# Cross-attention of a three-part decoder layer: all similarities of a tile in one burst, all value products in another, four PSUM banks in one ring

### What does this kernel compute?

```python
x = x + linear_attention(layernorm(x))      # 16 heads of 32
x = x + cross_attention(layernorm(x), ctx)  # 16 heads of 64
x = x + ffn(layernorm(x))                   # FP6 block-quantised activations and weight

def cross_attention(x, context):
    xn = layer_norm(x, g_norm)
    q, (k, v) = xn @ Wq, split(context @ Wkv)
    q, k = l2norm(q) * q_scale, l2norm(k) * k_scale
    sim = einsum('bhid,bhjd->bhij', q, k) * 8.0
    attn = softmax(sim)
    out = einsum('bhij,bhjd->bhid', attn, v) @ Wout
    return layer_norm(out, g_out)
```

### What was edited?

The rings `sim` and `av` become one ring, `heads`, of four banks, with the order sim0 to sim3, av0, av1. TensorE computes the similarities of all 16 heads right after the transposes of `xd`, both halves of the output projection without a transpose between, and the value products of all heads between the two halves of the query projection. The ring of the transposes has its items in another order, with the normalised input (`xt`) last. ScalarE and VectorE get new orders: the maxima of all groups come before the first reciprocal, the two copies of the value products and the two of the query transposes stand together, and the copy of `xt` follows them. In the steps written out, the low parts of the feed-forward weight are all made in step 3. GpSimd keeps its order. Not shown below: `sim.` and `av.` become `heads.` wherever they stand, some local names change, and `banks` takes a number of banks.

```diff
@@ -1003,19 +1003,19 @@
 
         tr = Ring(banks("b_tr"), sem("b_tr_full"), [
-            ("xd", LF, xdt_lo_done, 1, 1), ("pt0", LA, pt_done, 4, 1), ("pt1", LA, pt_done, 4, 2), ("qt0", LT, qt_done, 2, 1),
-            ("xt", LX, xt_lo_done, 1, 1), ("pt2", LA, pt_done, 4, 3), ("pt3", LA, pt_done, 4, 4), ("qt1", LT, qt_done, 2, 2)])
+            ("xd", LF, xdt_lo_done, 1, 1), ("pt0", LA, pt_done, 4, 1), ("pt1", LA, pt_done, 4, 2), ("pt2", LA, pt_done, 4, 3),
+            ("pt3", LA, pt_done, 4, 4), ("qt0", LT, qt_done, 2, 1), ("qt1", LT, qt_done, 2, 2), ("xt", LX, xt_lo_done, 1, 1)])
         proj = Ring(banks("b_proj"), sem("b_proj_full"), [
             ("out", LO, o_norm_done, 1, 1), ("ffn", LF, y_done, 1, 1), ("q0", LQ, q_raw_done, 2, 1), ("q1", LQ, q_raw_done, 2, 2)])
-        sim = Ring(banks("b_sim"), sem("b_sim_full"), [(f"sim{g}", LS, exp_done, 16, 4 * g + 4) for g in range(4)])
-        av = Ring(banks("b_av"), sem("b_av_full"), [(f"av{j}", LA, ot_lo_done, 2, j + 1) for j in range(2)])
+        heads = Ring(banks("b_heads", 4), sem("b_heads_full"), [(f"sim{g}", LS, exp_done, 16, 4 * g + 4) for g in range(4)] + [
+            (f"av{j}", LA, ot_lo_done, 2, j + 1) for j in range(2)])
         dve_passed, pool_passed = sem("b_dve_passed"), sem("b_pool_passed")
         def wq_raw(k):
             return stage[:, k // 2, INNER * (k % 2):INNER * (k % 2 + 1)]
-        wf_banks = sim.banks + av.banks
+        wf_banks = heads.banks
         block = ctx.enter_context(nc.Block())
...
@@ -1196,40 +1196,40 @@
                         act.wait_ge(proj.full, proj.filled(t - 1, "ffn"))
                     act.activation(xdt_hi[:], tr.bank(t, "xd")[:].rearrange("p (k c) -> p k c", k=KT), ACT.Copy).then_inc(xdt_hi_done, 1)
                 exponentials(s - LS, 0)
+                exponentials(s - LS, 1)
                 probs_t(s - LA, 0)
-                exponentials(s - LS, 1)
                 probs_t(s - LA, 1)
                 t = s - LA
                 if t.exists() and t.chunk == 0:
                     act.wait_ge(v_loaded, t.batch(16, 16))
                     if t.after(1):
-                        act.wait_ge(av.full, av.filled(t - 1, "av1"))
+                        act.wait_ge(heads.full, heads.filled(t - 1, "av1"))
                     for j in range(2):
                         act.activation(v_own[0:KEYS, 8 * j:8 * j + 8], v_stage[0:KEYS, 512 * j:512 * j + 512].rearrange("p (h c) -> p h c", c=D2),
                                        ACT.Copy).then_inc(v_own_done, 1)
-                query_t(s - LT, 0)
-                out_t(s - LA, 0)
-                t = s - LX
-                if t.exists():
-                    act.wait_ge(tr.full, tr.filled(t, "xt"))
-                    if t.after(2):
-                        act.wait_ge(proj.full, proj.filled(t - 2, "q1"))
-                    act.activation(xt_hi[:, t.pair], tr.bank(t, "xt")[:].rearrange("p (k c) -> p k c", k=KT), ACT.Copy).then_inc(xt_hi_done, 1)
                 exponentials(s - LS, 2)
-                query(s - LQ, 0)
                 probs_t(s - LA, 2)
                 probs_t(s - LA, 3)
+                exponentials(s - LS, 3)
                 t = s - LS + 1
                 if t.exists() and t.chunk == 0:
                     act.wait_ge(k_loaded, t.batch(16, 16))
                     if t.after(1):
-                        act.wait_ge(sim.full, sim.filled(t - 1, "sim3"))
+                        act.wait_ge(heads.full, heads.filled(t - 1, "sim3"))
                     for j in range(2):
                         act.activation(kt[:, 4 * j:4 * j + 4], kt_stage[:, 4 * j:4 * j + 4], ACT.Copy).then_inc(kt_done, 1)
-                exponentials(s - LS, 3)
+                query(s - LQ, 0)
+                out_t(s - LA, 0)
+                out_t(s - LA, 1)
+                query_t(s - LT, 0)
                 query_t(s - LT, 1)
+                t = s - LX
+                if t.exists():
+                    act.wait_ge(tr.full, tr.filled(t, "xt"))
+                    if t.after(2):
+                        act.wait_ge(proj.full, proj.filled(t - 2, "q1"))
+                    act.activation(xt_hi[:, t.pair], tr.bank(t, "xt")[:].rearrange("p (k c) -> p k c", k=KT), ACT.Copy).then_inc(xt_hi_done, 1)
                 query(s - LQ, 1)
-                out_t(s - LA, 1)
                 if s.base is None and s.off in (1, 2):
                     wout_high(s.off - 1)
                 if s.base is None and s.off == 3:
...
@@ -1346,6 +1346,13 @@
                 if t.exists():
                     dve.wait_ge(xdt_hi_done, t.count(1, 1))
                     dve.tensor_tensor(xdt_lo[:], tr.bank(t, "xd")[:].rearrange("p (k c) -> p k c", k=KT), xdt_hi[:].bitcast(F32), ALU.subtract).then_inc(xdt_lo_done, 1)
+                largest(s - LS, 1)
+                t = s - LU
+                if t.exists():
+                    dve.wait_ge(x2_done, t.count(1, 1))
+                    dve.bn_stats(stats[:, 2], x2[:, t.pair]).then_inc(f_stats_done, 1)
+                    wait_apart(dve, f_stats_done, t.count(1, 1), dve_passed)
+                    dve.bn_aggr(f_moments[:], stats[:, 2]).then_inc(f_moments_done, 1)
                 t = s
                 if t.exists():
                     p = t.pair
...
@@ -1353,14 +1360,9 @@
                     dve.bn_stats(stats[:, 0], x_in[:, p]).then_inc(stats_done, 1)
                     wait_apart(dve, stats_done, t.count(1, 1), dve_passed)
                     dve.bn_aggr(moments[:, p], stats[:, 0]).then_inc(moments_done, 1)
+                largest(s - LS, 2)
+                largest(s - LS, 3)
                 reciprocals(s - LS, 0)
-                largest(s - LS, 1)
-                t = s - LU
-                if t.exists():
-                    dve.wait_ge(x2_done, t.count(1, 1))
-                    dve.bn_stats(stats[:, 2], x2[:, t.pair]).then_inc(f_stats_done, 1)
-                    wait_apart(dve, f_stats_done, t.count(1, 1), dve_passed)
-                    dve.bn_aggr(f_moments[:], stats[:, 2]).then_inc(f_moments_done, 1)
                 reciprocals(s - LS, 1)
                 t = s - LO
                 if t.exists():
...
@@ -1370,6 +1372,10 @@
                     dve.bn_aggr(o_moments[:], stats[:, 1]).then_inc(o_moments_done, 1)
                 if s.base is None:
                     weights(s.off)
+                t = s - LU
+                if t.exists():
+                    dve.wait_ge(f_rstd_done, t.count(1, 1))
+                    dve.tensor_scalar(f_norm[:], x2[:, t.pair], f_moments[:, 0:1], f_rstd[:], ALU.subtract, ALU.mult).then_inc(f_norm_done, 1)
                 t = s
                 if t.exists():
                     p = t.pair
...
@@ -1383,46 +1389,40 @@
                     if t.after(1):
                         dve.wait_ge(x2_done, t.count(1))
                     dve.tensor_scalar(o_norm[:], proj.bank(t, "out")[:], o_moments[:, 0:1], o_rstd[:], ALU.subtract, ALU.mult).then_inc(o_norm_done, 1)
-                t = s - LU
-                if t.exists():
-                    dve.wait_ge(f_rstd_done, t.count(1, 1))
-                    dve.tensor_scalar(f_norm[:], x2[:, t.pair], f_moments[:, 0:1], f_rstd[:], ALU.subtract, ALU.mult).then_inc(f_norm_done, 1)
-                t = s - LF
-                if t.exists():
-                    dve.wait_ge(proj.full, proj.filled(t, "ffn"))
-                    dve.wait_ge(x2_bias_done, t.count(1, 1))
-                    if t.after(2):
-                        dve.wait_ge(stored[t.pair], t.halves(16))
-                    dve.tensor_tensor(y_out[:, t.pair], proj.bank(t, "ffn")[:], x2_bias[:, t.pair], ALU.add).then_inc(y_done, 1)
-                out_low(s - LA, 0)
-                largest(s - LS, 2)
-                t = s - LX
-                if t.exists():
-                    dve.wait_ge(xt_hi_done, t.count(1, 1))
-                    dve.tensor_tensor(xt_lo[:, t.pair], tr.bank(t, "xt")[:].rearrange("p (k c) -> p k c", k=KT),
-                                      xt_hi[:, t.pair].bitcast(F32), ALU.subtract).then_inc(xt_lo_done, 1)
+                reciprocals(s - LS, 2)
                 t = s - LU
                 if t.exists():
                     dve.wait_ge(f_norm_done, t.count(1, 1))
                     if t.after(1):
                         dve.wait_ge(xd_done, t.count(1))
                     quantise(f_norm[:], f_q8[:], f_scale, lambda m: t.count(4, 16 + m), f_q8_done)
-                reciprocals(s - LS, 2)
+                t = s - LF
+                if t.exists():
+                    dve.wait_ge(proj.full, proj.filled(t, "ffn"))
+                    dve.wait_ge(x2_bias_done, t.count(1, 1))
+                    if t.after(2):
+                        dve.wait_ge(stored[t.pair], t.halves(16))
+                    dve.tensor_tensor(y_out[:, t.pair], proj.bank(t, "ffn")[:], x2_bias[:, t.pair], ALU.add).then_inc(y_done, 1)
+                reciprocals(s - LS, 3)
                 squares(s - LQ, 0)
-                largest(s - LS, 3)
```

(126 more changed lines are left out.)

12 lines of the change are left out of this document (2 added, 10 removed).

### Where does the old version spend its time?

One profiled execution on the slowest core, in us unless ns is written; L12 is line 12 of the kernel. 1 busy time (PEld: TensorE's weight loads), 2 busy tenths in 40 slices (PEclk: granted clock), 3 DMA queues, 4 the chain that ended last, 5 costly groups with the idle time before them and its releaser, 6 DMA issues. The chain is left out here.

```text
span 2983.0 us, 59565 instructions
## 1 busy us (share of the span) xinstructions
PE 2861.5 (96%) x19856; PEld 2404.5 (81%) x19856; DVE 1749.3 (59%) x3562; ACT 1385.2 (46%) x3699; POOL 1293.1 (43%) x1628
## 2 busy tenths in 40 slices
PE   8988999999999999999669999999999999999997
PEld 6867888888888888888558888888888888888875
DVE  3434444444444444444456777777777777777764
ACT  3322222222222222222156666666667667666662
POOL 3442111111111111111247677676676676676663
PEclk9998999999999999999879999999999999999998
DMA  4432111111111111110311111111011111111100
GB/s 139 129 114 75 43 43 37 39 42 42 42 42 42 42 42 42 42 42 32 98 35 46 33 46 56 45 48 52 32 51 50 45 53 47 32 56 45 45 29 22
DMA packets 78846, 151.99 MB, mean 51 GB/s; under 512 B 16656, under 2 KB 16656, under 8 KB 78256
## 3 DMA queue, kind: packets, MB, share of 16 engines
q1 hardware_dynamic: 78768, 150.98, 16.1%
HBM read 101.47 MB, written 49.48 MB: 51 GB/s over the span
## 5 line engine op out<-in xcount | busy, mean ns | idle before, releaser
L1251 ACT ACTIVATE stage<-b_sim,b_shift,b_q_inv 128x121 f32<-128x121 f32 x1024 | 449.7, 450 | 233.1 <-DVE b_shift L1431 231.3
L366 POOL TENSOR_TENSOR a_kv_prev<-a_kv_sum,a_own_head 128x264 f32<-128x264 f32 x96 | 70.9, 758 | 698.8 <-DVE a_kv_sum L469 465.3
L1132 POOL TENSOR_TENSOR stage<-stage,b_inv 128x484 f32<-128x484 f32 x256 | 255.5, 998 | 167.6 <-DVE b_inv L1440 167.6
L574 PE MATMUL a_attb<-a_v_own,a_att 128*128 128x132 f32 x2048 | 264.4, 276 | 0.0
L574 PEld LDWEIGHTS a_attb<-a_v_own,a_att 128*128 128x128 f32 x2048 | 247.6, 190 | 1.3
L189 PE MATMUL b_proj<-b_wo_hi,b_ot_hi 128*128 128x512 f32 x512 | 214.9, 420 | 0.0
L189 PE MATMUL b_proj<-b_wq_hi,b_xt_hi 128*128 128x512 f32 x512 | 213.8, 418 | 0.0
L1251 ACT ACTIVATION_READ_ACCUMULATOR stage<-b_sim,b_shift,b_q_inv 128x1 f32 x1024 | 203.6, 199 | 0.0
L189 PE MATMUL b_proj<-b_wq_lo,b_xt_hi 128*128 128x512 f32 x512 | 202.9, 396 | 0.0
L189 PE MATMUL b_proj<-b_wq_hi,b_xt_lo 128*128 128x512 f32 x512 | 202.8, 396 | 0.0
L189 PE MATMUL b_proj<-b_wo_hi,b_ot_lo 128*128 128x512 f32 x512 | 202.3, 395 | 0.0
(11 more groups left out here) (199 smaller groups left out, 7702.1 us busy)
## 6 DMA issues: line engine op xcount, KB each, us to landing
a_x_in<-in_x SPq DMA_DIRECT2D x64, 256.0 KB, 2.6
a_x_res<-in_x SPq DMA_DIRECT2D x64, 256.0 KB, 2.6
x_scratch<-a_x_out SPq DMA_DIRECT2D x64, 256.0 KB, 2.0
b_x_in<-x_scratch SPq DMA_DIRECT2D x64, 256.0 KB, 2.6
b_x_res<-x_scratch SPq DMA_DIRECT2D x64, 256.0 KB, 2.7
out<-b_y_out SPq DMA_DIRECT2D x64, 256.0 KB, 2.0
keys_scratch<-c_kt SPq DMA_DIRECT2D x16, 488.0 KB, 6.2
b_kt_stage<-keys_scratch SPq DMA_DIRECT2D x16, 488.0 KB, 3.9
```

Source lines behind the costliest of these rows:

```text
L366: pool.tensor_tensor(kv_prev[:, 2 * j:2 * j + 2].rearrange("p g (h c) -> p g h c", h=HG), kv_sum[:, j].rearrange("p g (h c) -> p g h c", h ...
L574: last = pe.matmul(out, att[:, h, g, :], v_block(t.pair, g, h), start=(h == 0 and t.chunk == 0), stop=(h == HG - 1))
L1132: pool.tensor_tensor(prob[:, t.pair, heads, 0:KEYS], prob[:, t.pair, heads, 0:KEYS], inv[:, t.pair, heads].unsqueeze(2).broadcast_to([P, 4 ...
L1251: act.activation(prob[:, t.pair, n, 0:KEYS], sim.bank(t, f"sim{g}")[:, (n - 4 * g) * KPAD:(n - 4 * g) * KPAD + KEYS], ACT.Exp, bias=shift[ ...
```

### What were the times without the change?

| what | value |
|---|---|
| time, median of 3 (lowest, highest) | 2985.15 us (2981.95, 2987.29) |
| profiled execution: its own time | 2984.8 us |
| profiled execution: span | 2983.0 us |
| mean granted clock of TensorE | 0.982 |
| busy over the span: PE, PEld | 96%, 81% |
| busy over the span: DVE, ACT, POOL | 59%, 46%, 43% |

### Faster or slower?

Slower: a run takes 4.3% more time than it did.

| what | before | after |
|---|---|---|
| time, median of 4 (lowest, highest) | 2985.82 us (2981.95, 2987.29) | 3114.1 us (3111.86, 3114.96) |
| ratio, 95% interval | | 1.0431 (1.0412 to 1.0449) |
| profiled span | 2983.0 us | 3113.1 us |
| mean granted clock of TensorE | 0.982 | 0.978 |

What follows compares the result with a forecast made beforehand. The prediction took TensorE to bound the kernel where the change acts. From about 2985 us it took 30 us for seams and added 16 us for new waits, about 2971 us; it forecast 2972 us, range 2942 to 3012 us.

Steps and rivals of the forecast that it cites:

- TensorE bounds the kernel, and only seams and waits can move: Steady cross-attention: TensorE busy 398.32 of 400 us; all products stay, so only seams between its groups and short waits shrink.
- The bursts save 0.4 to 0.5 us a tile in seams: TensorE's group entries: one fewer into value products and similarities, one output-projection cut and a late wait gone; some 30 us.
- The late fourth exponentials hold the similarities in the kernel before: Seam into the similarities, about 0.37 us: partly a wait for the fourth group of exponentials of the tile before.
- The query transpose copy comes about 0.5 us late: ScalarE's first query transpose copy, behind exponentials and other copies, comes about 0.5 us after TensorE is ready.
- The first query projection comes close to a wait for VectorE's normalised output: VectorE's projection bank release, with first reciprocals behind all four maxima, comes close to the first query projection.
- Both waits cost 0.25 us a tile, or 0.8 at the worst: New TensorE waits: 0.25 us a tile, 16 us; at worst 0.8 us, ending near 3006 us; chance of slower 0.32.

### Why was the prediction wrong?

The prediction forecast 2972 us, slightly faster, in 2942 to 3012 us; measured were 3114.1 us. The main cause of the slowdown is a chain of waits from TensorE to ScalarE and back to TensorE. The value products were moved between the two halves of the query projection, and the transposes of the old raw queries (the result of that projection, which ScalarE copies out of PSUM) behind them. ScalarE has to copy the new first query half into the one buffer that those transposes still read. It stood about 1.8 us there each tile, with the two value copies and the query transpose copies behind it in its order, and TensorE then idled 1.81 us at the transposes of the normalised input, whose bank the query transpose copy frees. With a second buffer for the raw queries and nothing else, the kernel took 3008.23 us instead of 3114.1.

- *TensorE bounds the kernel, and only seams and waits can move.* Right. In the kernel before it is busy 398.32 of 400 us.
- *The bursts save 0.4 to 0.5 us a tile in seams.* Right in kind, too small in size. At full clock a tile of the changed kernel takes 24.22 us, of which about 2.11 us are lost at the long wait (0.79 us of transposes taking 2.90) and 0.6 us at the short one, which leaves 21.5 us. Tiles without the short wait give the same: 23.6 us less 2.11 with the input's statistics put back early in VectorE's order, and 22.2 us less 0.72 with the second buffer besides, 21.5 us both. Against the 22.28 us before, some 0.8 us are saved, the late wait of the next point included. Of this the rows give 0.20 for the similarities (1.09 twice before, 1.98 in one burst), 0.16 for the value products (1.03 twice, 1.90), 0.27 for the query transposes, which no longer run into value products (0.53 twice, 0.79 for eight unstopped), and 0.21 at the entry into the similarities; some 0.1 is lost where the value products now follow a projection (0.33 us from its last matmul to them, where its matmuls are 0.23 apart). The Trainium skill, "TensorEngine Tiling (Array Packing)", section Key Properties, says that a change of the tiling mode drains TensorE. The trace agrees: four transposes took 0.36 us before a full-array projection and 0.53 before 64-column products.
- *The late fourth exponentials hold the similarities in the kernel before.* In part. The price of this entry was read from one tile. Over 35 tiles the four transposes ahead of the similarities took 0.59 to 1.02 us before, 0.74 in the mean, and 0.53 in every tile of the changed kernel. The wait that the records show comes to 3.3 us in 800 us, 0.09 us a tile; how the rest of the 0.21 us divides between waiting and seam is open.
- *The query transpose copy comes about 0.5 us late.* This step failed. The place was right and the size was not: 1.81 us idle, 2.11 us lost. The prediction laid ScalarE's work end to end behind the probability copies and took both query copies to be free to run. It left out that the raw copy waits for the transposes of the tile before. These began 5.7 us ahead of the last matmul of the first query projection before (2209.35 against 2215.05 us), and 2.2 us behind it after (2209.24 against 2207.01 us). It is a wait that the diff does not show, as its line is unchanged; only what it waits for moved. With the two value copies moved behind the first query transpose copy and one buffer kept, the idle was 0.83 us and the time 3034.58 us: the order counts, but less than the buffer (0.42 us idle).
- *The first query projection comes close to a wait for VectorE's normalised output.* It did wait, 0.52 us a tile in the mean. The cause lay further back than the reciprocals behind the four maxima, which the prediction named: VectorE takes the input's statistics behind the second group's maxima and the feed-forward statistics, and GpSimd's chain of small operations starts late and delivers the reciprocal root late. With those statistics put back early, and the reciprocals left where they were, the wait was 0.07 us and the time 3066.84 us.
- *Both waits cost 0.25 us a tile, or 0.8 at the worst.* This term was too small by a factor of more than ten. They cost 2.11 and about 0.77 us in the mean (0.52 us idle, and some 0.25 us that the records hide), and the clock came on top. It was no term of the sum: behind the long wait, six to eight projection matmuls came 0.43 us apart instead of 0.23 in 7 of 31 tiles, with a granted clock of 0.50 between 2213.40 and 2215.40 us, and from 2000 to 2800 us the stretches of 200 us show 0.98 to 0.99. Such a tile took about 1.55 us more (25.84 us, where its like took 24.27), which is 0.35 us a tile in the mean. The Trainium skill, "TensorE: Matmul & The Clock Gate", Part 1, says that the clock takes only the two levels 4/8 and 8/8, half and full rate. The trace agrees: 0.43 and 0.23 us, with a granted clock of 0.50 and 1.00, and nothing steady between.

The terms close the account: -0.78 for seams and the wait of the kernel before, +2.11 and +0.77 for the two waits and +0.35 for the clock make +2.45 us a tile, and 24.74 - 22.28 = 2.46 us was measured. With both waits cut down together, the kernel took 2970.98 us, 0.9966 (0.9954 to 0.9977) of the time before. That this lies about 1 us from the 2972 us forecast is chance: it is another kernel, its steady part is no faster than before (22.35 us a tile in the mean against 22.28), and its gain is in the run-out, 82.8 against 97.3 us. What was not tried is a kernel with neither wait left at all; so whether the 0.8 us a tile can be had stays open.

### What carries over to other kernels?

When an operation moves in one engine's order, list every wait that names it, and above all the waits for an old reader of a single buffer: they stand on unchanged lines, and a late reader holds all that its waiter has queued behind. Where two engines wait for each other within a step, look for the buffer to double before reordering; here a second buffer brought 106 us, and moving one copy 80 us. Measure a wait from start to start of its neighbours, since the idle time shown for a pipelined engine is the smaller number (1.81 us against 2.11, and 0.43 against 0.68).

### What did the runs show of the hardware?

In the changed kernel, with one wait of 1.81 us and one of 0.25 to 1.09 us a tile, the granted clock fell behind the long wait in 7 of 31 tiles, while TensorE was busy 362.80 of 400 us. With the 1.81 us wait almost alone (VectorE's statistics of the input put back early) it fell in 2 of 33 tiles. With 0.83 us (the query transpose copy moved ahead) or 0.42 us (the second buffer) in place of the 1.81 us, and the other wait as it was, it fell in none of 33 and 34 tiles. Why it fell in some tiles and not in others was not tried.

In the run-out, where few tiles are left to overlap, the changed order ends sooner after the last query projection than the order before (86.5 us against 97.3). The granted clock is 0.88 there against 0.85. Why was not tried.

A short VectorE operation on 128x16 elements, which took 0.17 or 0.18 us in the kernel before, beside a GpSimd operation on 128x16, took 0.97 to 1.00 us in all 33 tiles of the changed one from 2000 to 2800 us. There GpSimd had a 128x512 product running, here from 2204.65 to 2205.93 us. The rows of VectorE, then those of GpSimd:

```profile
2204.98 0.98 DVE L1304 TENSOR_SCALAR b_f_scale<-b_f_scale 128x16 f32<-128x16 f32 x1
...
2206.61 1.45 DVE L1310 TENSOR_TENSOR b_f_q<-b_f_norm,b_f_scale 128x512 fp8e4<-128x512 f32 x1 [0.16 <-DVE b_f_scale L1308]
```

```profile
2204.65 1.28 POOL L1106 TENSOR_TENSOR b_o_norm<-b_o_norm,b_g_row 128x512 f32<-128x512 f32 x1
2206.23 1.28 POOL L1112 TENSOR_TENSOR b_x<-b_o_norm,b_x_res 128x512 f32<-128x512 f32 x1 [0.30 <-POOL b_o_norm L1106]
```

The small operation ended at 2205.96 us, with GpSimd's. With the input's statistics put back early, the GpSimd product had begun sooner in some tiles, and the small operation took 0.61 to 0.71 us there and still ended with it (0.69 us from 2018.69 us, beside 1.29 us from 2018.05 us). No run changed this alone, and neither of the two waits was traced to it.
